# Two layers on eight cores: the delta-rule state chain with its outputs two column groups on and its matmuls issued half by half

## The chip, the cores and the metric

One Trainium2 chip, all 8 cores, one launch. Every core does the same work on 2 of the 16 sequences of the batch ("row 0" and "row 1"), 512 tokens of 256 channels each; the cores do not talk to each other. The metric is the device time in microseconds of the slowest core.

## The reference

Input x is 16 x 512 x 256, all in fp32. Four blocks follow each other, each added to x after a layer norm of x: a time-mixing attention with decay, a mixture of experts (MoE), a delta-rule attention, and the same MoE again.

```python
x = x + attn_a(layernorm(x)); x = x + ffn(layernorm(x))
x = x + attn_b(layernorm(x)); x = x + ffn(layernorm(x))
```

The change touches `attn_b`, the delta rule, with 8 heads of 32 channels:

```python
q, k, v, beta = x@Wq, normalised(x@Wk), silu(x@Wv), sigmoid(x@Wb)   # per head
def step(S, inp):                       # S: 32 x 32 per head, one token after another
    S = S + beta * outer(k, v - k @ S)
    return S, q @ S                     # the output of the token
o = layernorm(outputs) * ln_w + ln_b
```

The MoE has 2 shared and 16 routed experts (hidden size 128), of which each token takes 4; the kernel computes all 18 for every token and weights them.

## The kernel before

The kernel has two halves, one for each pair of blocks. In the second half the delta rule is done in chunks of 32 tokens, so 16 steps `g` = 0 to 15 for each row; four steps make a tile of 128 tokens (`i = g // 4`, `c = g % 4`). Tile by tile, `project`, `turn` and `pairs` build the projections, their transposes and the products inside a chunk; `invert` and `cross` on VectorE invert a 32 x 32 triangular matrix for every chunk and head; the result goes through DRAM into `solved` (TB), and `apply` makes from it the left factors of the chain. The chain then runs over g with the state `S` (`d_s`, 128 x 2 x 128, block diagonal over heads, two halves `a` = 0, 1 of four heads each):

- `key_state`: TensorE multiplies the state from the left by the chunk's keys (L1571) and adds this to a bank KS, in the 32 partitions of column group `g % 4` (a tile's solved values are put into KS beforehand with 2 full-width matmuls, `solved_values`, L1557). ScalarE copies these 32 partitions into `vp` (L1672).
- `query` (TensorE only): first `values` of step g-1, 8 small matmuls of one head each (L1591), then the state times the chunk's queries, 2 matmuls (L1585). Both add up in a bank OB, in column group `g % 4` of their own step. On the first step of a tile there are no values, but a wait for ScalarE's copy of the tile before out of OB (semaphore `os`).
- `update`: TensorE waits for `vp` and adds keys times values to the state's bank SP (L1601); VectorE masks it into `S` (L1782), which releases the next `key_state`. On the last step of a tile, TensorE also does `solved_values` of the next tile and `values` of the step, and ScalarE copies OB, 128 partitions at once, into `O` (the tile `N`, L1677).
- `finish` (VectorE, GpSimd): the norm of the finished tile and the sum with x.

Each fp32 matmul leaves two records in the profile, so a step has 4 records of L1571, 16 of L1591, 4 of L1585 and 4 of L1601.

The order of all work is written out by hand in `SCHEDULE_2`; every engine walks it and does its own part of each word, in order. `+n` stands for the next n items of the running MoE: half a gate or up product (`g`, `u`, 3 matmuls of 512 columns, L350) or half a down product (`d`, 6 matmuls of 256 columns, L387). The chain of row 0 lies among `project`, `turn` and `pairs` of row 1, and then among row 1's `invert` and `cross`, with no MoE items. The chain of row 1 lies among MoE items of row 0:

```
rank_experts.1 apply.1.0 apply.1.1 +1 weigh.1 +2 key_state.1.0 +1 query.1.0 update.1.0 parts.1 key_state.1.1 +1
query.1.1 update.1.1 +2 key_state.1.2 query.1.2 +4 update.1.2 +1 key_state.1.3 +1 query.1.3 update.1.3 +3
key_state.1.4 query.1.4 +1 update.1.4 +1 finish.1.0.0 +1 key_state.1.5 +1 finish.1.0.1 query.1.5 finish.1.0.2 +1
...
```

The MoE's routed experts need their weights spread over all partitions: `parts` sends them to DRAM, and DMAs bring them back (`fb_spread`); VectorE multiplies by them (L557) and makes the product `fb_h` (L566), which ScalarE and GpSimd split into two fp16 parts (L459, L470). `u` of expert e waits for `fb_h` of expert e-1.

Of the kernel before, what the change touches and what calls it, by code (L numbers as in the profile page):

```python
# [6 lines left out]
CORES, ROWS, T, C = 8, 2, 512, 256  # L7
P = 128
# [54 lines left out]
    project_in.1 key_state.0.0 project.1.0 query.0.0 update.0.0 project.1.1 key_state.0.1 query.0.1 turn.1.0  # L63
    update.0.1 project.1.2 key_state.0.2 query.0.2 pairs.1.0 turn.1.1 update.0.2 project.1.3 pairs.1.1 key_state.0.3
    query.0.3 turn.1.2 update.0.3 key_state.0.4 query.0.4 finish.0.0.0 update.0.4 pairs.1.2 key_state.0.5
    finish.0.0.1 turn.1.3 query.0.5 update.0.5 key_state.0.6 query.0.6 finish.0.0.2 update.0.6 finish.0.0.3
    pairs.1.3 key_state.0.7 query.0.7 update.0.7 finish.0.0.4 key_state.0.8 finish.0.1.0 query.0.8 update.0.8
    finish.0.1.1 key_state.0.9 finish.0.1.2 query.0.9 update.0.9 invert.1.1.0 invert.1.1.1 invert.1.2.0 finish.0.1.3
    invert.1.2.1 key_state.0.10 query.0.10 invert.1.3.0 invert.1.3.1 invert.1.4.0 update.0.10 invert.1.4.1
    invert.1.5.0 invert.1.5.1 invert.1.6.0 invert.1.6.1 invert.1.7.0 invert.1.7.1 finish.0.1.4 invert.1.8.0  # L70
    invert.1.8.1 invert.1.9.0 key_state.0.11 invert.1.9.1 finish.0.2.0 invert.1.10.0 query.0.11 update.0.11
    invert.1.10.1 invert.1.11.0 invert.1.11.1 invert.1.12.0 key_state.0.12 query.0.12 update.0.12 key_state.0.13
    query.0.13 invert.1.12.1 finish.0.2.1 invert.1.13.0 finish.0.2.2 finish.0.2.3 invert.1.13.1 update.0.13
    invert.1.14.0 invert.1.14.1 invert.1.15.0 invert.1.15.1 key_state.0.14 query.0.14 update.0.14 cross.1.0.0
    key_state.0.15 finish.0.2.4 cross.1.0.1 query.0.15 cross.1.1.0 finish.0.3.0 cross.1.1.1 cross.1.2.0 finish.0.3.1
    cross.1.2.1 cross.1.3.0 cross.1.3.1 finish.0.3.2 update.0.15 cross.1.4.0 finish.0.3.3 cross.1.4.1 finish.0.3.4
    cross.1.5.0 cross.1.5.1 cross.1.6.0 cross.1.6.1 cross.1.7.0 ffn_turn.1 route.1 cross.1.7.1 rank_groups.1 +7
# [9 lines left out]
    finish.1.3.2 +5 finish.1.3.3 +1 finish.1.3.4 +7 ffn_turn.2 +3 route.2 +3 rank_groups.2 +13 rank_experts.2  # L87
    weigh.2 +2 ffn_out.1 +4 parts.2 +104 ffn_out.2
"""


def experts_in_order(k):
# [1851 lines left out]
```

## Time and profile before

| | |
|---|---|
| median of 3 runs | 698.86 us (697.61 to 762.05) |
| the profiled execution | 700.01 us |
| its span on the slowest core (core 1) | 698.2 us; the others 687.3 to 693.9 |
| granted clock, mean of each core | 0.910 to 0.938 |
| chain of row 0 (first key_state to last output copy) | 419.67 to 482.5 us |
| chain of row 1 | 514.89 to 589.3 us |
| busy: TensorE, VectorE, ScalarE, GpSimd | 599.0 (86%), 434.3 (62%), 244.9 (35%), 247.8 (35%) us |

The time is that of the slowest core and includes a little around its span. PE stands for TensorE, DVE for VectorE, ACT for ScalarE, POOL for GpSimd. PEclk is the granted clock of TensorE: 1.00 is 2.4 GHz, 0.50 is 1.2 GHz. In timelines, a row can stand for several records of a kind (xcount) with the time from the first start to the last end; records are pipelined, so a record lasts longer than the distance to the next one's start.

### The profile page before, as it was taken

What the parts mean: (1) busy time and instruction counts of PE and PEld (TensorE: products, weight loads), DVE (VectorE), ACT (ScalarE), POOL (GpSimd) and SP (SyncE); (2) the same over time, 40 slices, a digit from 0 to 9 for tenths busy, and PEclk for the clock granted to TensorE, in tenths of its full rate; (3) what the DMA queues carried; (4) which work ended last, traced back from release to release, by engine and by line L of the source; (5) the groups of instructions that cost most, each with busy time, mean ns of one, the idle gap of its engine ahead of it and who ended that gap; (6) DMA issues with size and microseconds to landing.
All of it is one profiled execution on the core that took longest, in us unless ns stands there. A gap on an engine that the chain in (4) does not pass through costs nothing.

```text
span 698.2 us, 11440 instructions; the slowest of 8 cores (687.3 to 698.2 us)
## 1 busy us (share of the span) xinstructions
PE 599.0 (86%) x4526; PEld 373.7 (54%) x4526; DVE 434.3 (62%) x882; ACT 244.9 (35%) x501; POOL 247.8 (35%) x221
## 2 busy tenths in 40 slices
PE   1798886987899999787989979965699999979996
PEld 0274332764456666464545556754476666645654
DVE  3443669887957766466479964489945445773433
ACT  0346832415233323254523315510222222423332
POOL 1042588634335322237543326530102121223232
PEclk9997878987789999989999999985699999999999
DMA  7700003000021012020422020110212110114220
GB/s 215 236 1 0 1 18 118 3 0 1 1 77 32 31 46 61 1 91 13 96 92 73 33 62 6 22 37 1 60 19 92 35 43 32 30 33 120 61 61 31
DMA packets 35783, 34.71 MB, mean 50 GB/s; under 512 B 19601, under 2 KB 25810, under 8 KB 35218
## 3 DMA queue, kind: packets, MB, share of 16 engines
q1 hardware_dynamic: 35730, 33.98, 16.8%
q8 instruction: 36, 0.59, 0.4%
q14 instruction: 17, 0.14, 0.1%
HBM read 30.69 MB, written 3.28 MB: 49 GB/s over the span
## 4 chain that ended last, share of the span: by engine, by line
PE 35%; DVE 9%; DMA 5%; POOL 2%; ACT 2%; issue 2%; SPq 1%; POOLq 0%; DVEq 0%
PE bank L350 13%; PE bank L387 7%; PE bank L1601 2%; PE bank L1585 2%; PE bank L1591 2%; PE bank L1499 2%; PE bank L1571 2%; DMA fb_spread<-fb_weights 2%; PE bank L1547 2%; PE bank L1529 1%; DMA solved<-t_scratch 1%; POOL fb_hp L470 1%; DVE q L1733 1%; DVE fb_h L566 1%; DVE fb_th L557 1%
## 5 line engine op out<-in xcount | busy, mean ns | idle before, releaser
L470 POOL TENSOR_TENSOR fb_hp<-fb_h,fb_hp 128x512 f16<-128x512 f32 x54 | 64.5, 1195 | 165.8 <-ACT fb_hp L459 165.8
L387 PE MATMUL bank<-WD,fb_hp 128*128 128x256 f16 x648 | 80.3, 273 | 8.0 <-POOL fb_hp L470 7.9
L387 PEld LDWEIGHTS bank<-WD,fb_hp 128*128 128x128 f16 x648 | 61.6, 98 | 28.9 <-POOL fb_hp L470 13.7
L557 DVE TENSOR_TENSOR fb_th<-fb_th,fb_spread 128x512 f32<-128x512 f32 x48 | 36.4, 758 | 62.8 <-ACT fb_th L451 50.4
L459 ACT CAST fb_hp<-fb_h 128x512 f16<-128x512 f32 x54 | 33.4, 618 | 87.7 <-DVE fb_h L566 87.6
L350 PE MATMUL bank<-fb_xt,WU 128*128 128x512 f16 x216 | 54.6, 383 | 2.6 <-DVE fb_h L566 2.6
L350 PE MATMUL bank<-fb_xt,WG 128*128 128x512 f16 x216 | 56.0, 390 | 0.1
L451 ACT ACTIVATE fb_th<-bank,FS 128x512 f32<-128x512 f32 x54 | 37.1, 687 | 45.0 <-PE bank L350 45.0
L566 DVE SCALAR_TENSOR_TENSOR fb_h<-bank,FU,fb_th 128x512 f32<-128x512 f32 x54 | 40.5, 749 | 8.5 <-PE bank L350 3.9
L470 POOL TENSOR_TENSOR gate_down<-gate_down 128x512 f16<-128x512 f32 x18 | 21.3, 1185 | 53.6 <-ACT gate_down L459 53.6
L268 POOL TENSOR_TENSOR ve<-ve,consts 128x1 f32<-128x1 f32 (+1 forms) x20 | 16.0, 800 | 66.2 <-DVE ve L263 63.2
L350 PEld LDWEIGHTS bank<-fb_xt,WU 128*128 128x128 f16 x216 | 20.6, 99 | 27.4 <-DVE fb_h L566 4.0
L1782 DVE TENSOR_TENSOR d_s<-bank,consts 128x256 f32<-128x256 f32 x30 | 12.7, 423 | 31.7 <-PE bank L1601 31.5
L1272 POOL TENSOR_TENSOR wm<-we,consts 128x512 f32<-128x512 f32 x16 | 20.6, 1306 | 31.0 <-ACT we L970 30.9
L350 PEld LDWEIGHTS bank<-fb_xt,WG 128*128 128x128 f16 x216 | 20.9, 100 | 18.6 <-issue 3.0
L387 PE MATMUL bank<-WD,gate_down 128*128 128x256 f16 x216 | 27.7, 278 | 2.3 <-POOL gate_down L470 2.3
L350 PE MATMUL bank<-gate_down,WG 128*128 128x512 f16 x108 | 28.2, 393 | 0.3 <-DVE gate_down L487 0.3
L1571 PE MATMUL bank<-d_s,kbT 128*32 128x128 f32 x128 | 21.7, 296 | 7.7 <-DVE d_s L1782 7.6
L350 PE MATMUL bank<-gate_down,WU 128*128 128x512 f16 x108 | 28.1, 393 | 0.0
L1672 ACT COPY vp<-bank 32x256 f32<-32x256 f32 x32 | 11.6, 363 | 46.0 <-PE bank L1571 45.5
L387 PEld LDWEIGHTS bank<-WD,gate_down 128*128 128x128 f16 x216 | 21.2, 100 | 11.0 <-POOL gate_down L470 4.6
L350 PE MATMUL bank<-qT,WU 128*128 128x512 f16 x108 | 26.3, 379 | 0.1
(321 smaller groups left out, 1286.5 us busy)
## 6 DMA issues: line engine op xcount, KB each, us to landing
fb_spread<-fb_weights SPq DMA_DIRECT2D x48, 256.0 KB, 3.2
up<-fa_weights SPq DMA_DIRECT2D x12, 256.0 KB, 3.2
gate_down<-in_gate SPq DMA_DIRECT2D x1, 2304.0 KB, 15.1
up<-in_up SPq DMA_DIRECT2D x1, 2304.0 KB, 20.7
gate_down<-in_down SPq DMA_DIRECT2D x1, 2304.0 KB, 10.4
X<-in_x SPq DMA_DIRECT2D x2, 512.0 KB, 13.7
WR<-in_w_rkvo SPq DMA_DIRECT2D x1, 1024.0 KB, 7.7
gate_down<-fa_weights SPq DMA_DIRECT2D x4, 256.0 KB, 3.0
```

What stands on the lines that cost most here:

```text
L268: pool.tensor_tensor(ve[row][:, a:b, 1], ve[row][:, a:b, 0], K32["nhalf"][:, 0:b - a], ALU.pow)\
L350: last = pe.matmul(bank[:, :], w[:, pw, a, e * EH:e * EH + EH], self.xt[k][:, px, a, :], start=a == 0 and n == 0, stop=a == NH - 1 and n == 2)
L387: last = pe.matmul((YA, YB)[t // 2][:, (t % 2) * C:(t % 2) * C + C], self.hp[:, e % 2, ph, t * P:t * P + P], WD[:, pw, e, :], start=e == 0 ...
L451: act.activation(self.th[:, :], GB[:, :], ACT.Silu, scale=FS[:, e:e + 1]).then_inc(self.s["tanh"], 1)
L459: act.copy(self.hp[:, e % 2, 0, :], self.h[:, :]).then_inc(self.s["hi"], 1)
L470: eng.tensor_tensor(self.hp[:, e % 2, 1, :], self.h[:, :], self.hp[:, e % 2, 0, :], ALU.subtract)\
L557: dve.tensor_tensor(th, th, self.spread[r % SLOTS], ALU.mult).then_inc(self.s["wd"], 1)
L566: dve.scalar_tensor_tensor(self.h[:, :], UBK[:, :], self.up_factor[:, e:e + 1], th, ALU.mult, ALU.mult).then_inc(self.s["h"], 1)
L1272: pool.tensor_tensor(WM[:, n, :].rearrange("p (h q) -> p h q", q=RQ), WE[row][:, i * RH + 8 * n:i * RH + 8 * n + 8].unsqueeze(2).to_broadc ...
L1499: last = pe.matmul(b[:, :], XT[:, a, i * P:i * P + P], WKV[:, a, :], start=a == 0, stop=a == NH - 1)
L1547: last = pe.matmul(b[32 * (h % 4):32 * (h % 4) + 32, at:at + P], xs[:, 2 * n + j, 32 * h:32 * h + 32], TB[:, 2 * n + j, h, :], start=True, ...
L1571: last = pe.matmul(KS[rows, a * P:a * P + P], KBT[row][:, a, toks], S[:, a, :], start=False, stop=a == NH - 1)
```

## The change

Three edits, in one:

1. `outputs(g)` gives column group `(g + 2) % 4` of OB in place of `g % 4`. So the output copy on ScalarE becomes two copies of 64 partitions each, which put the halves of OB back in order; `os` is signalled by the second.
2. `query` is no longer a word of the schedule. It is called inside `key_state`, after each of the two halves of the key-state product, with that half: `values` of step g-1 for the four heads of the half, then the query matmul of the half. The increment of `ks`, for which ScalarE waits, stays at the second half of the key-state product.
3. So on a tile's first step the wait for `os` stands between the two halves of the key-state product, and all values and queries run before MoE items, `project`, `turn` and others that stood between `key_state` and `query` in the schedule. `update` still does `values` of a tile's last step in one go.

The numbers and kinds of matmuls are the same. The schedule (lines 60 to 91) loses its words `query.*` and nothing else.

```diff
-    rank_experts.1 apply.1.0 apply.1.1 +1 weigh.1 +2 key_state.1.0 +1 query.1.0 update.1.0 parts.1 key_state.1.1 +1
-    query.1.1 update.1.1 +2 key_state.1.2 query.1.2 +4 update.1.2 +1 key_state.1.3 +1 query.1.3 update.1.3 +3
-    key_state.1.4 query.1.4 +1 update.1.4 +1 finish.1.0.0 +1 key_state.1.5 +1 finish.1.0.1 query.1.5 finish.1.0.2 +1
-    update.1.5 +4 key_state.1.6 finish.1.0.3 query.1.6 update.1.6 +3 key_state.1.7 +1 finish.1.0.4 +2 query.1.7
-    update.1.7 key_state.1.8 +3 query.1.8 update.1.8 +2 key_state.1.9 +1 finish.1.1.0 +2 query.1.9 update.1.9 +1
-    key_state.1.10 +1 finish.1.1.1 query.1.10 +1 finish.1.1.2 update.1.10 finish.1.1.3 +5 finish.1.1.4 +1
-    key_state.1.11 query.1.11 update.1.11 key_state.1.12 +3 finish.1.2.0 +1 query.1.12 update.1.12 +1 finish.1.2.1
-    +2 key_state.1.13 finish.1.2.2 +2 query.1.13 update.1.13 +1 key_state.1.14 +1 query.1.14 update.1.14 +1
-    key_state.1.15 +1 finish.1.2.3 finish.1.2.4 +1 query.1.15 update.1.15 +2 finish.1.3.0 +3 finish.1.3.1
+    rank_experts.1 apply.1.0 apply.1.1 +1 weigh.1 +2 key_state.1.0
+    +1 update.1.0 parts.1 key_state.1.1 +1 update.1.1 +2 key_state.1.2 +4 update.1.2 +1 key_state.1.3 +1 update.1.3
...
                         for a in range(NH):
                             last = pe.matmul(KS[rows, a * P:a * P + P], KBT[row][:, a, toks], S[:, a, :],
                                              start=False, stop=a == NH - 1)
-                        last.then_inc(D[row]["ks"], 1)
+                            if a == NH - 1:
+                                last.then_inc(D[row]["ks"], 1)
+                            query(row, g, a)
 
                     def outputs(g):
-                        return OB[32 * (g % 4):32 * (g % 4) + 32, 0:C]
-
-                    def query(row, g):
+                        at = 32 * ((g + 2) % 4)
+                        return OB[at:at + 32, 0:C]
+
+                    def query(row, g, a):
+
                         i, c = g // 4, g % 4
                         if c > 0:
-                            values(row, g - 1)
-                        elif i > 0:
+                            values(row, g - 1, (4 * a, 4 * a + 4))
+                        elif i > 0 and a == 0:
                             pe.wait_ge(D[row]["os"], i)
-                        for a in range(NH):
-                            pe.matmul(outputs(g)[:, a * P:a * P + P], QT[row][:, a, g * 32:g * 32 + 32], S[:, a, :],
-                                      start=a == 0, stop=False)
-
-                    def values(row, g):
+                        pe.matmul(outputs(g)[:, a * P:a * P + P], QT[row][:, a, g * 32:g * 32 + 32], S[:, a, :],
+                                  start=a == 0, stop=False)
+
+                    def values(row, g, heads):
                         i, c = g // 4, g % 4
-                        for h in range(DH):
+                        for h in range(*heads):
                             last = pe.matmul(outputs(g)[:, 32 * h:32 * h + 32], PT[row][:, i, h, :],
                                              VP[:, c, 32 * h:32 * h + 32], start=False, stop=h == DH - 1)
-                        if c == 3:
+                        if c == 3 and heads[1] == DH:
                             last.then_inc(D[row]["o"], 1)
 
                     def update(row, g):
@@ -1605,10 +1605,10 @@
                         if c == 3:
-                            values(row, g)
+                            values(row, g, (0, DH))
@@ -1674,7 +1674,8 @@
                     def update(row, g):
                         if g % 4 == 3:
                             act.wait_ge(D[row]["o"], g // 4 + 1)
-                            act.copy(O[row][:, g // 4, :], OB[:, 0:C]).then_inc(D[row]["os"], 1)
+                            act.copy(O[row][0:64, g // 4, :], OB[64:128, 0:C])
+                            act.copy(O[row][64:128, g // 4, :], OB[0:64, 0:C]).then_inc(D[row]["os"], 1)
```

## Rows read from the trace of the kernel before

**Rows 1.** busy time by stage: us, then busy us (instructions) per engine, PEclk, DMA

```profile
419.00:456.00 37.00, 35.00 (x430) 25.18 (x429) 16.36 (x45) 20.75 (x65) 20.68 (x23) 1.00 0.09 16
475.00:500.00 25.00, 13.03 (x97) 10.44 (x98) 23.44 (x47) 3.39 (x8) 1.58 (x3) 0.50 0.00 1
517.00:592.00 75.00, 74.89 (x701) 48.35 (x701) 33.41 (x72) 20.90 (x41) 15.91 (x18) 1.00 0.15 51
```

**Rows 2.** chain of waits, 412 to 520 us: start us, us, what

```profile
495.04 1.94 DVE q L1761
```

**Rows 3.** timeline of row 1's step 2: start us, us, engine, what [idle before]

```profile
522.19 0.30 PE L1571 MATMUL bank<-d_s,kbT 128*32 128x128 f32 x1
522.20 0.31 PE L1591 MATMUL bank<-vp,pT 128*32 128x32 f32 x4
522.32 0.27 PE L1571 MATMUL bank<-d_s,kbT 128*32 128x128 f32 x1
...
522.65 0.27 PE L1585 MATMUL bank<-d_s,qT 128*32 128x128 f32 x1
...
523.18 0.28 PE L387 MATMUL bank<-WD,fb_hp 128*128 128x256 f16 x1
...
522.85 0.36 ACT L1672 COPY vp<-bank 32x256 f32<-32x256 f32 x1 [2.76 <-PE bank L1571]
```

**Rows 4.** timeline of TensorE, row 1's step 1

```profile
517.98 0.62 PE L1571 MATMUL bank<-d_s,kbT 128*32 128x128 f32 x4
518.54 0.82 PE L350 MATMUL bank<-fb_xt,WG 128*128 128x512 f16 x3
519.29 0.60 PE L1591 MATMUL bank<-vp,pT 128*32 128x32 f32 x13
519.70 0.30 PE L1585 MATMUL bank<-d_s,qT 128*32 128x128 f32 x1
...
520.25 0.71 PE L1601 MATMUL bank<-vp,kh 128*128 128x128 f32 x4
```

**Rows 5.** timeline of TensorE, row 1's step 4

```profile
533.02 0.62 PE L1571 MATMUL bank<-d_s,kbT 128*32 128x128 f32 x4
...
534.02 0.82 PE L350 MATMUL bank<-fb_xt,WG 128*128 128x512 f16 x3
```

**Rows 6.** timelines: output copies in row 0's step 4 and row 1's step 8

```profile
443.36 0.38 ACT L1677 COPY N<-bank 128x256 f32<-128x256 f32 x1
443.63 0.36 ACT L1672 COPY vp<-bank 32x256 f32<-32x256 f32 x1
...
443.79 0.62 PE L1585 MATMUL bank<-d_s,qT 128*32 128x128 f32 x4 [0.71 <-ACT N L1677]
...
551.32 0.30 PE L1571 MATMUL bank<-d_s,kbT 128*32 128x128 f32 x1
...
551.64 0.37 ACT L1677 COPY N<-bank 128x256 f32<-128x256 f32 x1 [3.28 <-PE bank L1591]
```

**Rows 7.** timelines of VectorE and TensorE, the first spread weights

```profile
524.40 0.69 DVE L557 TENSOR_TENSOR fb_th<-fb_th,fb_spread 128x512 f32<-128x512 f32 x1 [2.98 <-DMA fb_spread<-fb_weights]
525.13 0.75 DVE L566 SCALAR_TENSOR_TENSOR fb_h<-bank,FU,fb_th 128x512 f32<-128x512 f32 x1
...
526.24 0.81 PE L350 MATMUL bank<-fb_xt,WU 128*128 128x512 f16 x3
```

**Rows 8.** timeline of VectorE, row 0's second part

```profile
470.98 0.42 DVE L1782 TENSOR_TENSOR d_s<-bank,consts 128x256 f32<-128x256 f32 x1 [1.25 <-PE bank L1601]
...
478.84 0.42 DVE L1782 TENSOR_TENSOR d_s<-bank,consts 128x256 f32<-128x256 f32 x1 [0.52 <-PE bank L1601]
```

**Rows 9.** timelines: VectorE's mask in row 1's step 1; TensorE, row 0's step 14

```profile
521.00 0.42 DVE L1782 TENSOR_TENSOR d_s<-bank,consts 128x256 f32<-128x256 f32 x1 [3.07 <-PE bank L1601]
...
475.74 0.42 PE L1571 MATMUL bank<-d_s,kbT 128*32 128x128 f32 x1 [1.21 <-DVE d_s L1782]
...
477.58 1.22 PE L1601 MATMUL bank<-vp,kh 128*128 128x128 f32 x4
```

More of the change, by code:

```diff
@@ L62 @@
     +3 cross.0.6.0 +6 cross.0.6.1 +1 cross.0.7.0 +6 cross.0.7.1 +7 ffn_out.0 norm_x2.1 apply.0.0 apply.0.1
[L63 to L66, printed above, removed]
@@ L72 @@
[L72 to L76, printed above, removed]
@@ L87 @@
-    finish.1.3.2 +5 finish.1.3.3 +1 finish.1.3.4 +7 ffn_turn.2 +3 route.2 +3 rank_groups.2 +13 rank_experts.2
-    weigh.2 +2 ffn_out.1 +4 parts.2 +104 ffn_out.2
+    project_in.1 key_state.0.0 project.1.0 update.0.0 project.1.1 key_state.0.1 turn.1.0 update.0.1 project.1.2
+    key_state.0.2 pairs.1.0 turn.1.1 update.0.2 project.1.3 pairs.1.1 key_state.0.3 turn.1.2 update.0.3
+    key_state.0.4 finish.0.0.0 update.0.4 pairs.1.2 key_state.0.5 finish.0.0.1 turn.1.3 update.0.5 key_state.0.6
+    finish.0.0.2 update.0.6 finish.0.0.3 pairs.1.3 key_state.0.7 update.0.7 finish.0.0.4 key_state.0.8 finish.0.1.0
@@ new lines @@
+    update.0.8 finish.0.1.1 key_state.0.9 finish.0.1.2 update.0.9 invert.1.1.0 invert.1.1.1 invert.1.2.0
+    finish.0.1.3 invert.1.2.1 key_state.0.10 invert.1.3.0 invert.1.3.1 invert.1.4.0 update.0.10 invert.1.4.1
+    invert.1.5.0 invert.1.5.1 invert.1.6.0 invert.1.6.1 invert.1.7.0 invert.1.7.1 finish.0.1.4 invert.1.8.0
+    invert.1.8.1 invert.1.9.0 key_state.0.11 invert.1.9.1 finish.0.2.0 invert.1.10.0 update.0.11 invert.1.10.1
+    invert.1.11.0 invert.1.11.1 invert.1.12.0 key_state.0.12 update.0.12 key_state.0.13 invert.1.12.1 finish.0.2.1
@@ new lines @@
+    invert.1.13.0 finish.0.2.2 finish.0.2.3 invert.1.13.1 update.0.13 invert.1.14.0 invert.1.14.1 invert.1.15.0
+    invert.1.15.1 key_state.0.14 update.0.14 cross.1.0.0 key_state.0.15 finish.0.2.4 cross.1.0.1 cross.1.1.0
+    finish.0.3.0 cross.1.1.1 cross.1.2.0 finish.0.3.1 cross.1.2.1 cross.1.3.0 cross.1.3.1 finish.0.3.2 update.0.15
+    cross.1.4.0 finish.0.3.3 cross.1.4.1 finish.0.3.4 cross.1.5.0 cross.1.5.1 cross.1.6.0 cross.1.6.1 cross.1.7.0
+    ffn_turn.1 route.1 cross.1.7.1 rank_groups.1 +7 rank_experts.1 apply.1.0 apply.1.1 +1 weigh.1 +2 key_state.1.0
@@ new lines @@
+    +1 update.1.0 parts.1 key_state.1.1 +1 update.1.1 +2 key_state.1.2 +4 update.1.2 +1 key_state.1.3 +1 update.1.3
+    +3 key_state.1.4 +1 update.1.4 +1 finish.1.0.0 +1 key_state.1.5 +1 finish.1.0.1 finish.1.0.2 +1 update.1.5 +4
+    key_state.1.6 finish.1.0.3 update.1.6 +3 key_state.1.7 +1 finish.1.0.4 +2 update.1.7 key_state.1.8 +3 update.1.8
+    +2 key_state.1.9 +1 finish.1.1.0 +2 update.1.9 +1 key_state.1.10 +1 finish.1.1.1 +1 finish.1.1.2 update.1.10
+    finish.1.1.3 +5 finish.1.1.4 +1 key_state.1.11 update.1.11 key_state.1.12 +3 finish.1.2.0 +1 update.1.12 +1
@@ L89 @@
+    finish.1.2.1 +2 key_state.1.13 finish.1.2.2 +2 update.1.13 +1 key_state.1.14 +1 update.1.14 +1 key_state.1.15 +1
+    finish.1.2.3 finish.1.2.4 +1 update.1.15 +2 finish.1.3.0 +3 finish.1.3.1 finish.1.3.2 +5 finish.1.3.3 +1
+    finish.1.3.4 +7 ffn_turn.2 +3 route.2 +3 rank_groups.2 +13 rank_experts.2 weigh.2 +2 ffn_out.1 +4 parts.2 +104
+    ffn_out.2
 """
@@ L1607, in update @@
                         if c == 3:
-                            values(row, g)
+                            values(row, g, (0, DH))
                     stages = dict(project_in=project_in, project=project, turn=turn, pairs=pairs, apply=apply,
-                                  key_state=key_state, query=query, update=update)
+                                  key_state=key_state, update=update)
                     follow(ORDER_2, ffn.on_tensor(pe), stages)
```

5 lines of the change are left out of this document (removed).

## The prediction

> **What bounds the kernel now.** I read the stage table first, because an average over the span hides which engine sets each stage. The state chain runs twice: for row 0 from 419.7 us to about 482, and for row 1 from 514.9 to 589. The reader should see three regimes in it [rows 1]. From 517 to 592 TensorE is busy 74.89 of 75 us at a granted clock of 1.00 (2.4 GHz): every slot of TensorE that the change frees there is span, unless a new wait appears. From 475 to 500 VectorE is busy 23.44 of 25 us and the clock is at 0.50 (1.2 GHz): TensorE slots are worth nothing there. From 419 to 456 nobody is full (TensorE 35.00 of 37), so that part is settled by chains. Then I read the chain of waits: from 460 to 499 it lies on VectorE's inversion (its longest piece is in [rows 2]), from 517 to 612 on TensorE. Last, the timeline of single chain steps, since the edit is about how a step's matmuls lie beside each other.
>
> A step's own matmuls are 4 key-state records (each fp32 matmul is two records), 16 values records of the step before, 4 query records, and 4 update records. I call the first three the burst, and price it from its first start to the start of the next full-width matmul.
>
> **What the array does in a burst.** Where nothing stands between key_state and query, the burst takes 522.19 to 523.18 = 0.99 us [rows 3]. The key-state records start every 0.11 us; values records start in between (522.20, before the second key-state record at 522.32), although they stand behind all four in program order. The queries start at 522.65, when the last key-state record has left, then again every 0.11. So records of different column groups run side by side, and those of one group in turn: before, the queries share the group of the key-state product. Where the schedule puts expert work between, the step pays 518.54 - 517.98 = 0.56 for the key-state product alone and 520.25 - 519.29 = 0.96 for values and queries, 1.52 in all, and about 0.10 more for going back from full width to 32 columns (three gate matmuls, 3 x 0.216 = 0.65, take 0.75 from 518.54 to 519.29) [rows 4]. There thirteen values records run, 0.41 us, before the first query starts; three values records run after it. So some three records wait in a group's queue while the next ones are handed to other groups.
>
> **The new burst.** Three groups: key-state (g), values of g-1 (g+1), queries (g+2), and the order is 2 key-state, 8 values, 2 query, twice. I lay it out with those slots. Key-state records start at 0, 0.11; eight values at 0.032 apart are handed over by 0.17 (three may wait), so the first query starts at 0.18 and the second half of the key-state product is there in time for 0.22 and 0.33, as before. The second eight values are handed over by 0.43, the last two queries start at 0.44 and 0.55, and the next full-width matmul comes 0.20 after the last start (as 522.98 to 523.18): **0.75 us**. No row of before shows three groups at once; the bounds are 0.56 (one group's 4 records alone) and 0.99 (queries not overlapped at all). I take 0.75 because its slots are those of [rows 3] and [rows 4]. A tile's first step has no values: before 534.02 - 533.02 = 1.00 [rows 5], now 2 key-state, 2 query, twice, in two groups: 0.56.
>
> **Row 1, sixteen steps.** The order decides what a shorter burst is worth.
> Nine steps (1, 3, 5, 7, 9, 10, 13, 14, 15) have expert work between key_state and query: 1.52 + 0.10 - 0.75 = 0.87 each, **-7.8**. The work that stood between now stands after the burst and still covers ScalarE's copy of the product (start of the burst to start of the copy 0.66, copy 0.36, so update may start at 1.08 [rows 3]; burst plus one item is 1.40). Step 2 has no work between but four items after: 0.99 - 0.75, **-0.2**. Steps 6 and 11 have neither: their update waits for the copy until 1.08 anyway, **0**. Of the tiles' first steps, 0 has an item between (0.56 + 0.55 + 0.10 - 0.56 = 0.65) and 4 has not (1.00 - 0.56 = 0.44): **-1.1**.
> Steps 8 and 12 have to pay. The output copy of the finished tile used to hold up the queries alone; now its wait stands between the two halves of the key-state product, and everything in TensorE's queue (second half, experts, update) is behind it. In step 8 the product starts at 551.32, the copy at 551.64 [rows 6]. The change makes it two copies of 64 partitions. No row shows one: between 0.36 (32 partitions) and 0.37 (128 partitions) for the same 256 columns, and copies that follow at once start 0.27 apart (443.36, 443.63), so the pair ends 0.64 after its start, at 552.28. The burst then takes about 1.00 + 0.54 = 1.54 against 1.11 + 0.10 before: +0.33 each, **+0.7**. The copies' further 0.27 x 8 of ScalarE are hidden, that engine being a third busy (20.90 of 75) [rows 1].
> One new wait is outside the chain. VectorE waits at 524.40 for the first spread weights from DMA, the third expert's product ends at 525.88, and TensorE's next up matmul, which needs it, starts at 526.24: 0.36 of slack [rows 7]. By then TensorE has gained 0.65 + 0.87 + 0.24 = 1.76, the DMA, whose data leave TensorE right after step 0's update, only 0.65. So TensorE stalls once, 1.76 - 0.65 - 0.36 = **+0.8** (0.75).
> Sum of row 1: -7.8 - 0.2 - 1.1 + 0.7 + 0.8 = **-7.6**. All later work follows in the same order and moves with it.
>
> **Row 0.** First part, to 456. Two kinds of terms. Gains: step 0's burst (-0.4 of it gets past GpSimd, which prepares row 1's pairs and is as full as ScalarE there, 20.68 and 20.75 of 37 us [rows 1], in one chain with it), step 3's -0.3, step 5's, which has transposes in between (-0.8, of which ScalarE's queue lets 0.5 through). Steps 6, 7 and 9 wait for the copy at 1.08 as before, 0. Costs: at steps 4 and 8 there is no expert work to hide the output copy. Before, the product was done and its copy ran while the queries waited (0.71 us for ACT N at 443.79) [rows 6]; now product, wait and copy are in series. Step 4: output copies 443.36 to 444.00, last key-state record 0.13 later, copy 0.30 after that, update 0.42 after that, 444.88 against 444.35 = +0.5; step 8 likewise +0.5. Together -0.4 - 0.3 - 0.5 + 1.0 = -0.2, and I take **0**, since the terms are partly hidden behind each other; bounds -1.5 (no cost) and +1.0 (no gain).
> Second part, VectorE's. Only its own waits for TensorE can shrink: 1.25 us at 470.98 and 0.52 at 478.84, both for the update [rows 8]. At the half clock the burst (1.84 us from 475.74 to the update at 477.58 [rows 9]) is longer than product plus copy (1.52), so each wait loses 0.33: **-0.7**.
>
> **Sum.** -7.6 + 0 - 0.7 = -8.3 us. The profiled execution took 700.01 us (span 698.2), 0.2% above the median of 698.86; so 691.7 for it and **690.6** for the median, 1.2% less.
>
> **A rule that speaks against it.** The trace has a values record start at 522.20, ahead of key-state records that precede it in the program [rows 3]. By the Trainium skill, "TensorE: Matmul & The Clock Gate", Part 3, matmuls start and end strictly in program order. By that rule the second half of the key-state product would stand behind eight values and two queries.
>
> **Rivals.**
> (a) Strictly in order, each record starting no earlier than the one before it. Then the first eight values start from 0.11 on, the queries at 0.34 and 0.45, the second product half at 0.45 and 0.56, the last query at 0.90: a burst of 1.10, and the copy starts 0.2 later. Row 1: 9 x 0.52 = -4.7, steps 0 and 4 -0.9, steps 8 and 12 +0.8, steps 2, 6, 11 +0.5, no stall: -4.3. Row 0: +1.0 on its copy-bound steps. Together -3.3: **695.6**. Against it speak the rows of the burst [rows 3]; for it only that three groups with this interleaving are not in the trace. That is the case of the page's rule above.
> (b) The change does not do what it says: queries still end up after the product and the values, burst 0.99. Then only the merging of bursts is left: 9 x 0.63 = -5.7, steps 8 and 12 +1.2, the stall +0.4, row 0 0: -4.1, **694.8**. Against it: in [rows 3] nothing but the shared group explains why the queries wait while values still run.
> (c) The clock falls early. TensorE gets emptier in row 0, and at step 4 a new hole opens (wait for both copies). If the granted clock went to 1.2 GHz there, at about 442 instead of 466, the eight steps 4 to 11 would each take 1.52 instead of 1.08 to their update and 1.26 instead of 0.75 from there to VectorE's mask (477.58 to 478.84 against 520.25 to 521.00) [rows 4, 8, 9], about +1.0 each, and two blocks of pair products +1.0: +9 to +10. The time is then **699 to 701**, slower than before. It decides only from a fall before about 445; a fall at 456 costs 2 to 3 us and leaves a gain. Against it: the clock stays at 1.00 through 456 with TensorE 2 us idle in all [rows 1].
> (d) More than forecast: bursts at 0.56, no stall at the spread weights, the gains of row 0's first part without its costs: -8.3 - 11 x 0.19 - 0.8 - 1.5 = -12.7, **686**.
>
> **How the numbers follow.** Forecast 0.66, (a) 0.11, (b) 0.08, (c) 0.07, (d) 0.08. The range from 687 to 697 holds the forecast with the bounds of its terms and (a) and (b); it leaves out (c) and most of (d). A measurement of this kernel tells a change of some 2% from none. 2% faster would be 684.9, beyond even (d)'s sum, 0.06; 2% slower, 712.8, needs (c) and more, 0.03; the rest, 0.91, is within.
>
> **What would show it.** In the profile after: bursts of 0.7 to 0.8 us in row 1 with query records starting between key-state records; 9 steps of row 1 shorter by 0.8 to 0.9; steps 6 and 11 with a TensorE wait for ACT vp of some 0.3; steps 8 and 12 of row 1 with a wait for ACT N and longer bursts; row 1's chain some 67 us instead of 75; one TensorE wait for DVE fb_h near 524; row 0's last output about where it was. It is wrong if ScalarE's copy of the product starts over 0.75 after the burst's start (then (a)), if query records start only after the last key-state one (then (b)), or if PEclk drops before 456 (then (c)).

## The result and the profile after

The changed kernel takes 687.22 us (median of 6 runs, 685.01 to 689.74) where the kernel before takes 697.06 on the same chip: ratio 0.9864, 95% interval 0.9841 to 0.9887, so 9.5 us less (7.9 to 11.1). Forecast were 690.6 us and 8.3 less, with a range from 687 to 697: the time lies 0.2 us above its lower end. Of the 3.4 us to the forecast, 1.8 are the kernel before, which it took at 698.86. The profiled execution took 687.59 us.

The spans of single cores come first, here of the kernel after (us, mean granted clock):

```profile
core 3: 678.2 us, clock 0.921
...
core 7: 685.8 us, clock 0.905
```

The slowest core went from 698.2 to 685.8 us, 12.4 less, more than the runs say. Core 1, the slowest of before, began row 0's chain at 419.7 us where the median core began at 413.9, and nothing of the change runs before that; after, core 7 begins at 415.1. A step is therefore compared start to start inside the chains, and a stage by its median and its lowest core. Row 0's and row 1's chain run from their first key-state matmul to the copy of step 15's product, the rest of the span is the tail (us, worked out from the starts in each core's timeline; median, and lowest of the eight cores):

```
kernel                        row 0's chain   between   row 1's chain    tail
before                        59.71  59.12      34.13   71.19  71.19    111.56
after                         60.43  59.37      34.43   63.67  63.09    110.91
1 column shift only           60.17  60.14      32.91   70.76  70.75    111.58
2 merged bursts only          60.10  59.56      33.73   65.38  65.37    111.32
3 merged, in halves, no shift 65.98  60.06      33.41   66.47  66.46    111.09
4 shift and merge, no halves  60.61  59.65      33.17   65.13  65.12    111.13
5 the changed kernel again    60.95  59.37      33.07   63.17  63.09    110.90
6 changed + early copies      58.97  58.53      33.04   61.08  60.97    110.88
7 as 6 + queries first        60.72  58.47      33.13   60.33  60.26    110.81
8 as 6 + items moved          60.29  58.55      33.28   60.83  60.47    110.92
9 as 6 + both                 58.55  58.41      32.94   59.84  59.69    110.81
10 changed + queries first    60.54  59.35      34.52   63.26  62.20    110.81
11 the changed kernel again   60.62  59.36      32.84   63.20  63.09    110.91
```

In the executions of kernels 2 to 9 some cores had a granted clock of 0.81 before row 0's chain or in it, so for these the lowest core of row 0 counts, and times of whole runs are compared only where a ratio is given.

The gain is row 1's chain (-7.5) and the part of the tail that holds step 15's burst (-0.65). Row 0's chain did not get shorter: +0.7 in the median, +0.25 on the lowest core.

The stage table of the kernel after, core 7, with the stages shifted to where they now lie (columns as in [rows 1]):

```profile
414.40:451.40 37.00, 31.72 (x429) 22.90 (x428) 17.34 (x45) 21.40 (x66) 20.76 (x23) 1.00 0.09 16
470.40:495.40 25.00, 11.69 (x96) 9.26 (x97) 23.73 (x47) 3.75 (x9) 1.62 (x3) 0.50 0.00 1
511.00:574.50 63.50, 61.20 (x668) 40.21 (x668) 32.35 (x66) 20.98 (x42) 14.16 (x15) 1.00 0.18 56
```

Against [rows 1]: in row 0 TensorE is busy 31.72 us instead of 35.00, and the time has not followed. From 470 on VectorE is as full as before. In row 1 TensorE was busy all but 0.1 of 75 us; now 2.3 of 63.5 us are idle: new waits, which the timeline names. Its burst in row 1's step 1, against [rows 3] and [rows 4]:

```profile
513.41 0.30 PE L1568 MATMUL bank<-d_s,kbT 128*32 128x128 f32 x1
513.42 0.31 PE L1591 MATMUL bank<-vp,pT 128*32 128x32 f32 x4
513.55 0.27 PE L1568 MATMUL bank<-d_s,kbT 128*32 128x128 f32 x1
...
513.58 0.30 PE L1585 MATMUL bank<-d_s,qT 128*32 128x128 f32 x1
...
513.66 0.27 PE L1568 MATMUL bank<-d_s,kbT 128*32 128x128 f32 x1
...
513.96 0.27 PE L1585 MATMUL bank<-d_s,qT 128*32 128x128 f32 x1
514.17 0.82 PE L347 MATMUL bank<-fb_xt,WG 128*128 128x512 f16 x3
514.83 0.61 PE L1601 MATMUL bank<-vp,kh 128*128 128x128 f32 x4
515.27 1.46 PE L347 MATMUL bank<-fb_xt,WU 128*128 128x512 f16 x6
```

The reader should see three things. A query record starts at 513.58, before the third key-state record at 513.66. The burst takes 514.17 - 513.41 = 0.76 us. And update, behind experts, takes 515.27 - 514.83 = 0.44; before, directly behind a burst, 0.55 (520.25 in [rows 4], next matmul 520.80). A tile's first step, against [rows 5], is 527.40 - 526.84 = 0.56:

```profile
526.84 0.30 PE L1568 MATMUL bank<-d_s,kbT 128*32 128x128 f32 x1
526.84 0.30 PE L1585 MATMUL bank<-d_s,qT 128*32 128x128 f32 x1
...
527.40 0.82 PE L347 MATMUL bank<-fb_xt,WG 128*128 128x512 f16 x3
```

The new waits of TensorE in row 1, in steps 2, 6 and 8:

```profile
521.01 0.82 PE L347 MATMUL bank<-fb_xt,WU 128*128 128x512 f16 x3 [0.38 <-DVE fb_h L563]
...
536.17 0.71 PE L1601 MATMUL bank<-vp,kh 128*128 128x128 f32 x4 [0.26 <-ACT vp L1672]
...
542.96 0.41 PE L1568 MATMUL bank<-d_s,kbT 128*32 128x128 f32 x2
543.98 0.30 PE L1585 MATMUL bank<-d_s,qT 128*32 128x128 f32 x1 [0.62 <-ACT N L1678]
543.99 0.30 PE L1568 MATMUL bank<-d_s,kbT 128*32 128x128 f32 x1
```

In row 0's step 4, ScalarE and TensorE, against [rows 6]:

```profile
437.83 0.37 ACT L1649 COPY kbT<-bank 128x256 f32<-128x256 f32 x1
438.23 0.37 ACT L1677 COPY N<-bank 64x256 f32<-64x256 f32 x1
438.61 0.36 ACT L1678 COPY N<-bank 64x256 f32<-64x256 f32 x1
...
439.03 0.30 PE L1585 MATMUL bank<-d_s,qT 128*32 128x128 f32 x1 [1.42 <-ACT N L1678]
...
439.49 0.36 ACT L1672 COPY vp<-bank 32x256 f32<-32x256 f32 x1 [0.51 <-PE bank L1568]
...
439.90 0.71 PE L1601 MATMUL bank<-vp,kh 128*128 128x128 f32 x4 [0.25 <-ACT vp L1672]
```

TensorE waits 1.42 us for the copies, and key-state product, wait and copy are now in series. VectorE in row 0's second part, against [rows 8], and the longest piece of the chain of waits, against [rows 2]:

```profile
467.12 0.42 DVE L1783 TENSOR_TENSOR d_s<-bank,consts 128x256 f32<-128x256 f32 x1 [0.92 <-PE bank L1601]
...
474.64 0.42 DVE L1783 TENSOR_TENSOR d_s<-bank,consts 128x256 f32<-128x256 f32 x1 [0.19 <-PE bank L1601]
```

```profile
490.83 1.93 DVE q L1762
```

Both waits shrank by 0.33 (1.25 and 0.52 before); the inversion is as it was.

### The profile page after: what moved, and what is told of

Read it like the earlier page. It is cut to its first block, busy times and chain, and to the rows that moved or that the text cites. A ratio compares the mean times of both kernels' runs of the same rounds, so it can differ in the third digit from the quotient of the medians.

```text
span 685.8 us, 11448 instructions; the slowest of 8 cores (678.2 to 685.8 us)
## 1 busy us (share of the span) xinstructions
PE 582.7 (85%) x4526; PEld 364.0 (53%) x4526; DVE 435.5 (64%) x882; ACT 248.6 (36%) x509; POOL 247.9 (36%) x221
## 4 chain that ended last, share of the span: by engine, by line
PE 34%; DVE 8%; POOL 5%; DMA 4%; ACT 3%; issue 2%; SPq 1%; POOLq 0%; DVEq 0%
PE bank L347 15%; PE bank L384 8%; PE bank L1601 2%; PE bank L1544 2%; POOL ss L1825 1%; PE bank L1591 1%; PE bank L1496 1%; POOL fb_hp L467 1%; DMA solved<-t_scratch 1%; POOL solved L1842 1%; PE bank L1526 1%; PE bank L1568 1%; DVE fb_h L563 1%; DVE q L1762 1%; DMA t_scratch<-inverses 1%
## 5 line engine op out<-in xcount | busy, mean ns | idle before, releaser
L384 PE MATMUL bank<-WD,fb_hp 128*128 128x256 f16 x648 | 81.8, 277 | 6.3 <-POOL fb_hp L467 6.3
L347 PE MATMUL bank<-qT,WG 128*128 128x512 f16 x108 | 27.4, 391 | 0.0
```

The source lines that it names most:

```text
L347: last = pe.matmul(bank[:, :], w[:, pw, a, e * EH:e * EH + EH], self.xt[k][:, px, a, :], start=a == 0 and n == 0, stop=a == NH - 1 and n == 2)
L384: last = pe.matmul((YA, YB)[t // 2][:, (t % 2) * C:(t % 2) * C + C], self.hp[:, e % 2, ph, t * P:t * P + P], WD[:, pw, e, :], start=e == 0 ...
```

## The experiments

**1. Shift alone.** The kernel before, with the outputs two column groups on and the copy in two parts; query still stands where it stood.

```
-                        return OB[32 * (g % 4):32 * (g % 4) + 32, 0:C]
+                        at = 32 * ((g + 2) % 4)
+                        return OB[at:at + 32, 0:C]
...
-                            act.copy(O[row][:, g // 4, :], OB[:, 0:C]).then_inc(D[row]["os"], 1)
+                            act.copy(O[row][0:64, g // 4, :], OB[64:128, 0:C])
+                            act.copy(O[row][64:128, g // 4, :], OB[0:64, 0:C]).then_inc(D[row]["os"], 1)
```

> The kernel before with one edit: outputs in column group g+2 (and so two output copies); queries stay a word of their own, all after both halves of the key-state product. Theory H (hand-over): records are handed to the groups in program order, some three can wait per group, so queries that stand behind 16 values start at 0.43 us wherever their group is; the bursts stay 0.99 and 1.52, row 1's chain (first key-state product to the copy of step 15) stays 71.2 +- 0.2 us, row 0's grows by up to 0.7 (59.7 to 60.4) because the queries of steps 4 and 8 wait for two copies. Total +0 to +0.7 us. Rival G (the shared group alone holds the queries back): contiguous bursts fall to 0.75, row 1's chain loses 0.5 to 1 us, row 0's 0.3.

Row 1's chain 70.76 us, 0.43 less than before. Its step 2 (core 0, TensorE):

```profile
516.03 0.30 PE L1571 MATMUL bank<-d_s,kbT 128*32 128x128 f32 x1
...
516.38 0.27 PE L1571 MATMUL bank<-d_s,kbT 128*32 128x128 f32 x1
...
516.45 0.30 PE L1586 MATMUL bank<-d_s,qT 128*32 128x128 f32 x1
...
517.00 0.28 PE L387 MATMUL bank<-WD,fb_hp 128*128 128x256 f16 x1
```

The burst is 0.97 with the queries in a group of their own: the first starts at 0.42, when thirteen of the sixteen values ahead of it have started (as many as in [rows 4]). So a group of its own does not let a query pass the queue in program order; it has to be handed over earlier. In step 4, which has no values, the shift alone does the work: 1.00 falls to 0.57, all of the 0.43. My expectation of 71.2 with 0.2 either way missed it, as it priced no burst without values.

**2. Merge alone.** The changed kernel with the old column groups, the single copy, and the product, the values and the queries each whole, one behind the other.

```
-                            query(row, g, a)
+                        query(row, g)
...
+                        for a in range(NH):
+                            pe.matmul(outputs(g)[:, a * P:a * P + P], ...)
```

> Values and queries called straight after both halves of the key-state product (signal to ScalarE before them), in the old column group, one output copy. Theory M (most of the gain is that a step has one burst in place of two): burst 0.99 in every step, 8 steps of row 1's chain lose 0.63 each and the ninth in the tail, a stall of 0.3 for the first expert's product: row 1's chain 71.2 - 4.9 = 66.3, tail -0.5, row 0's chain 59.7 - 0.3; total -5.5 us of the full change's -9.5. Rival G (it is the side by side that pays): under 2 us.

Row 1's chain 65.38, 5.8 less than before: most of the gain needs neither the shift nor the halves, only that the two bursts of a step are one. Bursts are 0.99; steps 8 and 12 show no wait for the output copy ahead of their product (update at 3.17 and 3.92 us from the step's start; in the changed kernel 3.54 and 4.29), and there is no stall at the spread weights in step 2 (4.79 us, as before). It is 0.9 less than I expected, chiefly because five separated steps give 0.72 to 0.73 where I had 0.63 (0.5 in all; see below), step 0 gives 0.31 that I had not counted, and the stall of 0.3 did not come.

**3. Merge and halves, no shift.**

```
-                        at = 32 * ((g + 2) % 4)
-                        return OB[at:at + 32, 0:C]
+                        return OB[32 * (g % 4):32 * (g % 4) + 32, 0:C]
...
-                            act.copy(O[row][0:64, g // 4, :], OB[64:128, 0:C])
-                            act.copy(O[row][64:128, g // 4, :], OB[0:64, 0:C]).then_inc(D[row]["os"], 1)
+                            act.copy(O[row][:, g // 4, :], OB[:, 0:C]).then_inc(D[row]["os"], 1)
```

> The full change without the shift: half by half, but outputs in group g, with the key-state product; one output copy. Theory (a group's records run in turn): order in the group is 2 key-state, 2 query, 2 key-state, 2 query, so the second half of the product starts at 0.44, the copy of the product at 0.87 instead of 0.66, the burst is about 0.97. Row 1's chain about 67.4 (steps 6 and 11 +0.2, steps 8 and 12 dearer), row 0's 61 to 61.5, total -2.5 to -3.5 us. If groups did not matter, all as in the full change: copy at 0.66, row 1's chain 63.7.

Row 1's chain 66.47, 1.1 longer than with whole products (67.4 expected, too high by the same 0.9 as in experiment 2). Step 2 (core 0; TensorE, then ScalarE):

```profile
510.49 0.30 PE L1568 MATMUL bank<-d_s,kbT 128*32 128x128 f32 x1
...
510.73 0.27 PE L1584 MATMUL bank<-d_s,qT 128*32 128x128 f32 x1
...
511.06 0.27 PE L1568 MATMUL bank<-d_s,kbT 128*32 128x128 f32 x1
...
511.48 0.28 PE L384 MATMUL bank<-WD,fb_hp 128*128 128x256 f16 x1
```

```profile
511.37 0.36 ACT L1671 COPY vp<-bank 32x256 f32<-32x256 f32 x1 [1.82 <-PE bank L1568]
```

In one group, the two queries take the slots of the product's second half: its last record starts at 0.57 instead of 0.35, the copy at 0.88 instead of 0.66, and steps 6 and 11, which wait for it, pay 0.22 each. The whole burst is 0.99 all the same. Within a group records go in program order, 0.11 apart.

**4. Shift and merge, no halves.** As experiment 2, with the new column groups and copies.

> The full change without halves: both halves of the key-state product, then 16 values, then 4 queries, queries in group g+2. Theory H: the queries are handed over only when 13 values have gone, at 0.43, so bursts of 0.97 where there are values and 0.56 on a tile's first step: row 1's chain 66.1 (steps 0 and 4 gain 0.9, steps 8 and 12 lose 0.8 on two copies), total -5 to -6 us. Rival G (own group is all that counts): bursts 0.75, row 1's chain 63.7 as in the full change.

Row 1's chain 65.13 (66.1 expected), bursts 0.97 (the values still stand ahead of the queries), 0.57 in a tile's first step. In a merged burst the shift without the halves is worth 65.38 - 65.13 = 0.25 us and the halves without the shift cost 1.1; together they give 65.38 - 63.67 = 1.7.

**5. The changed kernel again**, beside the following three.

> The changed kernel itself, for comparison with the three beside it. Expected as measured: 0.986 of the kernel before; row 1's chain 63.7 us, row 0's 59.4 to 62.6, the long ones on cores whose clock falls before step 9.

63.17 in row 1, 63.09 on its lowest core and 59.37 on row 0's, both the same as in the first execution: the stage times repeat. What differs between executions is step 2 of row 1 and where the clock falls in row 0.

**6. Early copies.** Each half of an output tile is copied when its own two steps are done; steps 0 and 2 of a tile wait for their half alone.

```
-                        elif i > 0 and a == 0:
-                            pe.wait_ge(D[row]["os"], i)
+                        if i > 0 and a == 0 and c % 2 == 0:
+                            pe.wait_ge(D[row]["os"], 2 * i - 1 + c // 2)
...
-                        if g % 4 == 3:
-                            act.wait_ge(D[row]["o"], g // 4 + 1)
+                        if g % 4 >= 2:
+                            n = 2 * (g // 4) + g % 4 - 2
+                            act.wait_ge(D[row]["o"], n + 1)
...
+                            act.copy(O[row][to:to + 64, g // 4, :], OB[at:at + 64, 0:C]).then_inc(D[row]["os"], 1)
```

> The changed kernel, but each half of OB is copied out as soon as its two chunks are done (after steps 2 and 3 of a tile), and the queries of a tile's first step wait only for the first copy, those of its third for the second. Theory W (the wait for the output copies, between the two halves of the product, is what row 0 lost on steps 4 and 8 and row 1 on steps 8 and 12): bursts of 0.56 there; row 1's steps 8 and 12 lose 1.0 each, chain 61.6; row 0's steps 4 and 8 reach update 0.9 earlier each, chain 58.0 to 58.8, and no core's clock falls before step 9, since the hole is gone. Total -3 to -4 us against the changed kernel, 0.981 of before. Rival: VectorE's inversion sets row 0 whatever the chain does: row 0 stays at 60, total -2.

Row 1's chain 61.08, 2.1 less than the changed kernel beside it (63.17; lowest cores 60.97 and 63.09); the 2.6 to its first execution hold 0.5 of step 2, which differs between executions. Row 0's lowest core 58.53 against 59.37. Row 1's step 8 (core 0, TensorE) and ScalarE beside it:

```profile
534.17 0.30 PE L1568 MATMUL bank<-d_s,kbT 128*32 128x128 f32 x1
...
534.73 0.83 PE L384 MATMUL bank<-WD,fb_hp 128*128 128x256 f16 x6
```

```profile
534.39 0.36 ACT L1679 COPY N<-bank 64x256 f32<-64x256 f32 x1 [2.12 <-PE bank L1591]
```

The burst is 0.56 with the copy beside it. Steps 8 and 12 fell from 5.38 and 6.77 us to 4.37 and 5.66, row 0's steps 4 and 8 from 4.25 and 3.22 to 3.38 and 2.35. So it is the wait for the copies that costs there, and not the bursts. Row 0 keeps 0.84 of its 1.74: in step 9 VectorE's norm of the finished tile now stands ahead of the mask (2.75 us instead of 2.38), and from step 10 on, where VectorE sets the pace, another 0.5 goes. My expectation that the clock would then hold on every core was not met: on core 2 it fell 41.4 us into row 0.

**7. Queries first.** As 6, with the product whole, then the queries, then the values.

```
+                    def query(row, g):
+                        i, c = g // 4, g % 4
+                        if c % 2 == 0 and i > 0:
+                            pe.wait_ge(D[row]["os"], 2 * i - 1 + c // 2)
+                        for a in range(NH):
+                            pe.matmul(outputs(g)[:, a * P:a * P + P], ...)
+                        if c > 0:
+                            values(row, g - 1, (0, DH))
```

> As the one with early copies, but a step issues all of the product, then all 4 queries, then the 16 values, not half by half. Theory H (in order of the program, some three records waiting per group): queries start behind the product at once, values at 0.03 us, the last of them at 0.51, burst 0.71 to 0.75: row 1's chain 61.2 to 61.7, the same or up to 0.4 less than half by half. Rival (halves are needed to overlap): bursts near 0.98, row 1's chain 64.

Row 1's chain 60.33, 0.75 less than experiment 6. Ratio to the kernel before 0.9852 (0.9750 to 0.9954). The burst is 0.65, where I had expected 0.71 to 0.75 and a chain of 61.2 to 61.7: three records waiting per group price this order too high. The rows shown are those of experiment 9, which has the same burst (core 3, row 1's step 1; TensorE, then ScalarE):

```profile
505.72 0.30 PE L1568 MATMUL bank<-d_s,kbT 128*32 128x128 f32 x1
505.74 0.30 PE L1582 MATMUL bank<-d_s,qT 128*32 128x128 f32 x1
505.75 0.28 PE L1590 MATMUL bank<-vp,pT 128*32 128x32 f32 x3
505.86 0.27 PE L1568 MATMUL bank<-d_s,kbT 128*32 128x128 f32 x1
...
506.09 0.35 PE L1590 MATMUL bank<-vp,pT 128*32 128x32 f32 x6
506.38 0.39 PE L347 MATMUL bank<-fb_xt,WG 128*128 128x512 f16 x1
```

```profile
506.38 0.36 ACT L1671 COPY vp<-bank 32x256 f32<-32x256 f32 x1
```

A values record starts at 505.75, when three key-state and three query records that precede it in the program have not started. With strict order no values record could start before the last query, at 506.09. That rules rival (a) out, and here the trace disagrees with the rule of the Trainium skill's "TensorE: Matmul & The Clock Gate", Part 3, that matmuls start in program order.

**8. Items moved.** As 6, with one expert item ahead of each of the updates of steps 6 and 11 of row 1, which wait for the copy. In step 6 it comes from behind the update, in step 11 from before the key-state product. Of the schedule's lines only the words around the moved items are shown.

```
-    key_state.1.6 finish.1.0.3 update.1.6 +3 ...
+    key_state.1.6 +1 finish.1.0.3 update.1.6 +2 ...
...
-    ... finish.1.1.4 +1 key_state.1.11 update.1.11 ...
+    ... finish.1.1.4 key_state.1.11 +1 update.1.11 ...
```

> As the one with early copies, and one expert item moved into row 1's step 6 and one into step 11, from behind update to ahead of it, where TensorE waits 0.3 us for ScalarE's copy of the product. Theory (this wait is all that those steps lack): row 1's chain another 0.3 to 0.6 us less, 61.1, total -0.5. If the state's own loop binds there: 0.

Lowest core 60.47 against 60.97 in experiment 6. Step 6 fell from 3.68 to 3.26 us, steps 10 and 11 together from 9.15 to 9.08: the first wait was worth 0.4, the second next to nothing. There, in step 11, ScalarE's copy starts 1.32 us into the step instead of 0.66, behind an activation of the experts in its queue:

```profile
546.80 0.69 ACT L448 ACTIVATE fb_th<-bank,FS 128x512 f32<-128x512 f32 x1
547.51 0.37 ACT L1672 COPY vp<-bank 32x256 f32<-32x256 f32 x1
```

**9. All three together, 10. queries first alone, 11. the changed kernel again**, on one chip. In 9, too, the queries stand ahead of all sixteen values, as in 7. Of 10 there is a single execution.

> All three edits found so far in one kernel: each half of an output tile copied as soon as its two column groups are done, the queries issued with the first half of the values after a whole key-state product, and one full-width expert item moved ahead of the two updates of row 1 that waited for the copy (steps 6 and 11). If the three gains are independent, row 1's chain is the changed kernel's 63.7 less 2.6 (early copies), 0.7 (queries first) and 0.6 (items moved), 59.7 to 60.0 us, row 0's on an undisturbed core 58.5, tail 110.9: some 5.5 us less than the changed kernel, 681 to 682 where the kernel before takes 697. If queries first and the moved items earn the same time twice (both fill the wait of steps 6 and 11), row 1 stays at 60.3 to 60.5.

> The changed kernel with one difference: the key-state product whole, then two queries' matmuls and the values of the step before, instead of half by half; the output copies stay in one pair. Theory (groups run side by side, and each has a short queue): the product and the queries come first in their own groups, the values fill the gaps, a burst of 0.65 against 0.76, so 11 bursts in row 1 shorter by 0.1; but at steps 8 and 12 the wait for the copies stands behind the whole product again, so the product's copy starts at 0.66 to 0.76 after the burst's start and the steps' updates come earlier. Row 1 62.0 to 62.7 against 63.7, row 0's steps 4 and 8 with an update at 2.2 to 2.4 and 1.5 instead of 2.70 and 1.99. Rival (strictly in program order): the values would start only behind the queries, burst 0.9 to 1.0 and row 1 65 or more.

> The changed kernel once more, so that the combined version is compared with it on one chip: row 1's chain 63.1 to 64.2, row 0's 59.4 to 62.6 depending on where the clock falls, tail 110.9.

Experiment 9: row 1's chain 59.84 (59.7 to 60.0 expected), so the gains add up; row 0's 58.55. Ratio to before 0.9848 (0.9798 to 0.9899), where the changed kernel on the same chip has 0.9909 (0.9873 to 0.9945): the intervals overlap, so the runs alone do not separate the two; the stage times do (row 1's lowest core 59.69 against 63.09, row 0's 58.41 against 59.36). Its shortest run is 681.04 us, that of the changed kernel 686.45. Experiment 10: bursts 0.65, row 1's lowest core 62.20 and the median 63.26 (62.0 to 62.7 expected), as four cores had a long stall in step 2 (6.34 to 6.60 us); row 0's steps 4 and 8 reach their update at 2.38 and 1.67 us (changed kernel 2.70 and 1.99), but row 1's steps 8 and 12 do not gain, against my expectation (5.38 and 6.77 us, as in the changed kernel): TensorE itself waits there, and everything behind it.

## Why the prediction was right, and where it was not

**Row 1, the ledger.** Step lengths in us, start of the key-state product to start of the next (before: every core but core 5, whose step 2 took 5.78; after: core 7), and the change forecast:

```
step      0     1     2     3     4     5     6     7     8     9    10    11    12    13    14
before  3.09  4.21  4.79  6.04  3.48  6.07  3.68  5.06  5.11  4.87  7.37  2.57  6.40  4.23  3.56
after   2.36  3.24  5.10  5.08  3.05  5.20  3.68  4.19  5.38  3.91  6.58  2.57  6.77  3.27  2.59
change -0.73 -0.97 +0.31 -0.96 -0.43 -0.87  0.00 -0.87 +0.27 -0.96 -0.79  0.00 +0.37 -0.96 -0.97
said   -0.65 -0.87 +0.51 -0.87 -0.44 -0.87  0.00 -0.87 +0.33 -0.87 -0.87  0.00 +0.33 -0.87 -0.87
```

With step 15's -0.65, which lies in the tail, the sum is -8.2. The forecast said -7.6, a sum of rounded terms; unrounded they give -7.75.

- *The burst, 0.75 and 0.56.* Right in size (0.76, 0.56) and in mechanism. Experiments 1, 3 and 4 take it apart: own group, short queue, order within a group.
- *Nine separated steps, -7.8.* They gave -8.0 (eight in the table, and step 15). The term was mis-sized in its parts: where update used to stand directly behind the second burst (0.55) it now stands behind experts (0.44), 0.11 that I had not counted, visible in steps 1, 3, 9, 13 and 14. Step 7 has it too by its order, yet shows 0.87: step 8's product now starts 0.06 after the end of VectorE's mask (542.49 + 0.41 = 542.90, product at 542.96), so it waits for it; the mask stands behind the experts' `fb_h` (541.83, 0.75 us). Before, the mask had ended 0.32 ahead of the product. Step 10 gave 0.79, as the up product at 558.08 waits for the `fb_h` that ends at 558.02 and starts 0.07 late. Step 15 gave 0.65: the values of a tile's last step still stand in its update, so a second burst stays there.
- *Steps 6 and 11, nothing.* Right: the wait for the copy stands there, 0.26 and the same length. Experiment 8 shows that it was to be had by other work, in step 6.
- *Steps 8 and 12, +0.7.* They cost 0.64 together, and experiment 6, which takes the wait away, gave 1.0 and 1.1 back per step.
- *The stall at the spread weights, +0.75.* It came, at the place and for the reason given, as +0.55 on core 7: its row says 0.38 idle, but update starts at 520.02 and takes 0.44, so the next matmul could have started at 520.46 and did at 521.01. The idle column counts from the modelled end, not from the next slot. The size depends on when the DMA lands: step 2 took 4.55 to 5.67 us on the eight cores, 4.55 being no stall. The kernel before had this stall already, on one core of eight: on core 5 TensorE is idle for 0.81 us ahead of the same up product, and step 2 takes 5.78 instead of 4.79. The slack of 0.36 that I used was read on core 1 only.

**Row 0, first part: the step that failed.** I took 0 with bounds of -1.5 and +1.0; steps 0 to 9 changed by +0.24 on every core whose clock held until then. Steps 0 to 2 gave -0.36, 3 -0.30, 5 and 6 together -0.40, 9 -0.21; steps 4 and 8 cost +0.82 and +0.69 where I had +0.5 each. The two copies of 64 partitions start 0.38 apart (438.23, 438.61), not 0.27, the value that I had taken from a copy that follows one of 128 partitions; and the first of them starts 0.40 after the kbT copy ahead of it (437.83), where the whole copy started 0.27 after it (443.09 and 443.36). The trace of before had a better row for it than the two that I used, four copies of 32 partitions in a row (core 1):

```profile
441.58 1.49 ACT L1646 COPY solved<-bank 32x256 f32<-32x256 f32 x4
```

They start (1.49 - 0.37) / 3 = 0.37 apart. Experiment 6 gives back 0.87 in each of the two steps, so the wait for the pair is all of it.

**Row 0, second part, -0.7.** The two waits shrank by 0.33 each, as said, and where the clock falls at the same point (47.6 and 47.7 us into row 0 before, 48.0 after) steps 10 to 15 take 19.97 instead of 20.64 us. On the lowest cores, where it falls later, they take 19.0 in both kernels. Row 0's chain is still 0.7 longer in the median, through **rival (c), in part**: the clock fell early on some cores. The granted clock on core 5 (columns as in [rows 1]) and, on the same core, key-state records of steps 8 and 9 and two updates:

```profile
445.00:450.00 5.00, 3.45 (x42) 2.42 (x36) 2.19 (x7) 1.51 (x5) 1.50 (x3) 1.00 0.38 50
450.00:455.00 5.00, 3.82 (x53) 2.78 (x53) 3.74 (x18) 0.73 (x2) 0.60 (x2) 0.54 0.22 84
```

```profile
448.12 0.30 PE L1568 MATMUL bank<-d_s,kbT 128*32 128x128 f32 x1
...
448.99 0.71 PE L1601 MATMUL bank<-vp,kh 128*128 128x128 f32 x4 [0.25 <-ACT vp L1672]
...
450.75 0.42 PE L1568 MATMUL bank<-d_s,kbT 128*32 128x128 f32 x1
...
451.62 1.22 PE L1601 MATMUL bank<-vp,kh 128*128 128x128 f32 x4 [0.17 <-ACT vp L1672]
```

The fall, from 2.4 to 1.2 GHz, comes at 450.4, 38 us into row 0, behind step 8's wait for the copies; before, no core fell ahead of 47.6 us in. Row 0's chain is 62.63 us on this core and 59.37 on three cores where it fell only 50.9 us in: 3.3 us for a fall 38 us in, 1.1 to 1.8 for one at 44.4. The forecast had 2 to 3 us for a fall at 456 on the slowest core, and put (c) at a fall before 445. Its sign for (c), PEclk below 1.00 before 456, did come, on cores 5 and 6 (450.4 and 448.7). They were not the slowest cores, and so the result stayed inside the range: that is luck. The executions of experiments 5 and 11 show (c) where I had put it, behind step 4: on four cores the clock falls 25 us in, at step 4's update, but for 3.4 us only, and row 0's chain takes 60.9 to 61.0 us, 1.6 more and not 9. That the emptier TensorE causes these falls is argued from the order of events, not shown. In kernels before, 1 and 2 it falls ahead of 47.4 us on none of 24 cores. With early copies the fall at 25 us is gone, but on 7 of 22 cores that had no 0.81 it still falls between 38.8 and 41.9 us in, two of them in experiment 6.

**The sum.** Medians of the cores: chains and tail -7.5 - 0.65 + 0.7, between them +0.3, ahead of them -0.9: -8.0 us, where I had -8.3. The good agreement is luck in part: row 1 came out 0.6 lower than forecast, row 0 and what is between 1.7 higher, and the start, which the change does not touch, 0.9 lower. The remaining 1.5 us to the measured -9.5 are not explained; -8.0 lies just inside its interval of 7.9 to 11.1.

**Rivals.** (a) and (b) are ruled out by the burst of 0.76 and by 505.75 above. (d), 686, counted row 0's gains without its costs, bursts at 0.56 and no stall. The result is nearer to it than to the forecast (1.2 and 3.4 us), but not by its reasons: the bursts are 0.76, the stall came, and so did row 0's costs. Experiment 6 is what takes row 0's costs away, and with it the wait in row 1's steps 8 and 12.

## What to carry to other kernels

When small matmuls that use different column groups of the array stand together, price them by three rules that the rows of these kernels give: one group takes its records in program order, groups run side by side, and hand-over in program order stalls once some three records wait in one group. The third is inferred, from the thirteen values of [rows 4] and experiment 1; it gave 0.75 for the changed kernel's burst and 0.71 to 0.75 for one that took 0.65. So put the longest records first and let the short ones fill. First merge the bursts (5.8 of the 7.5 us of row 1's chain here), then order them. And before merging, look at which waits the merged block inherits: a wait that held up one engine's last item now holds up everything behind it, and here it was best removed by releasing its buffer in the parts in which it is used (2.1 us in row 1's chain).

## What the hardware showed that I had not expected

- With queries first, 24 records (4 key-state, 4 query, 16 values) take 0.65 us; the 8 records alone of a tile's first step take 0.56, so sixteen values cost 0.09.
- Two ScalarE copies of 64 partitions by 256 columns start 0.38 apart and four of 32 partitions 0.37, while a copy that follows one of 128 partitions starts 0.27 after it (443.36 and 443.63 in [rows 6]). Each takes 0.36 to 0.38 whatever its partitions, so the output tile in two parts costs 0.74 us in place of 0.38. Why the smaller ones do not overlap is open.
- Four fp32 matmul records of full width take 0.55 us directly behind a burst of 32-column records and 0.44 behind experts.
- On the lower clock level a key-state record takes 0.42 us instead of 0.27 and the update 1.22 instead of 0.71.
